# The second layer norm and the router of a vision tower, joined in rounds with four steps in flight

### What is the reference?

```python
def _layernorm(x, axis=-1, eps=1e-05):
    m = jnp.mean(x, axis=axis, keepdims=True)
    v = jnp.var(x, axis=axis, keepdims=True)
    return (x - m) / jnp.sqrt(v + eps)
...
        shared_out = _swiglu(xf @ shared_gate_up.T) @ shared_down.T
        logits = xf @ gate_w.T
        affinity = jax.nn.sigmoid(logits)
        routing_scores = affinity + expert_bias
        _, sel = jax.lax.top_k(routing_scores, TOP_K)
        sel_aff = jnp.take_along_axis(affinity, sel, axis=1)
        gating = sel_aff / (sel_aff.sum(axis=-1, keepdims=True) + 1e-09)
        combined = jnp.einsum('td,efd->tef', xf, expert_gate_up)
        hidden = _swiglu(combined)
        expert_out = jnp.einsum('tef,edf->ted', hidden, expert_down)
        sel_out = jnp.take_along_axis(expert_out, sel[:, :, None], axis=1)
        routed_out = jnp.einsum('tk,tkd->td', gating, sel_out)
        out = shared_out + routed_out
...
    h = _L0_tok_ref(x, L0_tok_W, L0_tok_b, L0_tok_cls_token, L0_tok_pos_emb)
    h = h + _L0_attn_ref(_layernorm(h, axis=-1), L0_attn_Wq, ...)
    h = h + _L0_ffn_ref(_layernorm(h, axis=-1), ...)
```

### What was edited?

The stage of the norm goes, and its work moves into the router's stage. Every engine then runs a list of rounds k = -2 to 7. In a round TensorE centres step k + 2, takes the variance and turns the roots of step k + 1, spreads the inverse of step k and takes its logits, and turns the gates of step k - 2; the other engines follow. Tiles are 384 tokens wide. Centring is one float32 product with no split of the input. The centred tile is copied into `xn` and scaled there in place; two of four squares move to GpSimd. The variance comes out replicated on 32 partitions for each span, the root is taken on all 128 x 384 values, three transposes turn the roots, VectorE inverts twelve columns of them, three transposes turn the inverses back into four rows, and one product for each span spreads a row. In the router most PSUM buffers become single, the counts of picked experts are summed in PSUM by twelve small products in place of one product and a reduction, and the copy of the three best becomes a memset of the other five. The splitting of the expert weights is laid out over the rounds.

```diff
-def norm_stage(nc, name, resid, xn, centre, mean_col, select, eye, eps, loads=()):
...
-        norm_stage(nc, "norm2", resid, xn, centre, mean_col, select, eye, eps,
-                   [(gu_raw[:, :, :], egu_t), (down_raw[:, :, :], ed_t)])
...
+            SPANS, BLOCKS = 4, 3
+            STEPS = XSTEPS
+            N = STEPS * SPANS
+            Q = XT // 128
             W = E + 8
-            STEPS = TILES // N
             CHUNKS = [0, 4, 8, 12, NE]
+            BY_POOL = (1, 3)
+            sq = sb4("sq2", [D, SPANS, XC])
+            std = sb4("std", [128, XC])
+            inv_std = sb4("inv_std2", [128, BLOCKS, SPANS])
+            inv_rows = sb4("inv_rows", [SPANS, XC])
...
+            cen_ps = ctx.enter_context(nc.psum_tensor("cen2_ps", [D, 2, 512], F32))
+            inv_ps = ctx.enter_context(nc.psum_tensor("inv2_ps", [D, 2, 512], F32))
+            var_ps = ctx.enter_context(nc.psum_tensor("var2_ps", [128, 512], F32))
+            logit_ps = ctx.enter_context(nc.psum_tensor("logit_ps", [128, 512], F32))
+            aff_ps = ctx.enter_context(nc.psum_tensor("aff_ps", [128, 512], F32))
+            gate_ps = ctx.enter_context(nc.psum_tensor("gate_ps", [128, 512], F32))
+            COUNT_AT = 256
...
+                def centring(i, c):
+                    n = i * SPANS + c
+                    after(pe, copied, n - 1)
+                    pe.matmul(cen_ps[:, n % 2, 0:XC], centre[:, :].bitcast(F32), resid[:, span(n)],
+                              start=True, stop=True).then_inc(centred, 1)
+                def variance(i):
+                    after(pe, rows_ready, i)
+                    for c in range(SPANS):
+                        pe.wait_ge(copied, i * SPANS + c + 1)
+                        if c in BY_POOL:
+                            pe.wait_ge(squared_p, i * 2 + BY_POOL.index(c) + 1)
+                        mm = pe.matmul(var_ps[32 * c:32 * c + 32, 0:XC], mean_cols[:, :], sq[:, c, :],
+                                       start=True, stop=True)
+                    mm.then_inc(var_ready, 1)
+                def turn_roots(i):
+                    pe.wait_ge(std_ready, i + 1)
+                    for b in range(BLOCKS):
+                        mm = pe.transpose(var_ps[:, bass.ts(b, 128)], std[:, bass.ts(b, 128)], eye[:, :])
+                    mm.then_inc(std_turned, 1)
+                def turn_back(i):
+                    pe.wait_ge(inv_std_ready, i + 1)
+                    for b in range(BLOCKS):
+                        mm = pe.transpose(var_ps[0:SPANS, bass.ts(b, 128)], inv_std[:, b, :], eye[:, :])
+                    mm.then_inc(turned_back, 1)
+                def spreading(i, c):
+                    n = i * SPANS + c
+                    pe.wait_ge(rows_ready, i + 1)
+                    after(pe, normed, n - 1)
+                    pe.matmul(inv_ps[:, n % 2, 0:XC], select[0:SPANS, c, :], inv_rows[:, :],
+                              start=True, stop=True).then_inc(spread, 1)
                 def logits(i):
-                    after(pe, aff_t_ready, i - 1)
+                    after(pe, aff_t_ready, i)
+                    if i == 0:
+                        pe.wait_ge(wide_ready, 1)
                     for c in range(SPANS):
-                        mm = pe.matmul(logit_ps[32 * c:32 * c + 32, i % 2, 0:XC], gw_wide[:, :],
-                                       xn[:, i * XT + c * XC:i * XT + (c + 1) * XC], start=True, stop=True)
+                        pe.wait_ge(normed, i * SPANS + c + 1)
+                        mm = pe.matmul(logit_ps[32 * c:32 * c + 32, 0:XC], gw_wide[:, :], xn[:, span(i * SPANS + c)],
+                                       start=True, stop=True)
                     mm.then_inc(logits_ready, 1)
                 def turn_affinities(i):
                     pe.wait_ge(aff_t_ready, i + 1)
-                    after(pe, picked_ready, i - 1)
+                    after(pe, picked_ready, i)
                     for b in range(BLOCKS):
-                        mm = pe.transpose(aff_ps[:, i % 2, bass.ts(b, 128)], aff_t[:, i % 2, bass.ts(b, 128)], eye[:, :])
+                        mm = pe.transpose(aff_ps[:, bass.ts(b, 128)], aff_t[:, i % 2, bass.ts(b, 128)], eye[:, :])
                     mm.then_inc(aff_ready, 1)
+                def count(i):
+                    pe.wait_ge(picked_ready, i + 1)
+                    after(pe, gate_stored, i)
+                    for q in range(Q):
+                        pe.matmul(gate_ps[0:1, COUNT_AT + i * E:COUNT_AT + i * E + E], ones[:, 0:1],
+                                  picked[:, i % 2, q, :], start=(q == 0), stop=(q == Q - 1), skip_group_check=True)
                 def turn_gates(i):
-                    pe.wait_ge(picked_ready, i + 1)
-                    after(pe, counted, i)
-                    pe.matmul(count_ps[0:1, 0:Q * E], ones[:, 0:1], picked[:, i % 2, :, :].rearrange("p q e -> p (q e)"),
-                              start=True, stop=True).then_inc(count_ready, 1)
                     pe.wait_ge(gate_ready, i + 1)
-                    after(pe, gate_stored, i - 1)
+                    after(pe, gate_stored, i)
                     by_q = gate[:, i % 2, :, :].rearrange("p q e -> p (q e)")
-                    pe.transpose(gate_ps[:, i % 2, 0:128], by_q[:, 0:128], eye[:, :])
-                    pe.transpose(gate_ps[0:64, i % 2, 128:256], by_q[:, 128:192], eye[:, :]).then_inc(gate_turned, 1)
-                pe.wait_ge(wide_ready, 1)
-                logits(0)
-                logits(1)
-                turn_affinities(0)
-                turn_affinities(1)
-                for i in range(STEPS):
-                    if i + 2 < STEPS:
-                        logits(i + 2)
-                    turn_gates(i)
-                    if i + 2 < STEPS:
-                        turn_affinities(i + 2)
+                    pe.transpose(gate_ps[:, 0:128], by_q[:, 0:128], eye[:, :])
+                    pe.transpose(gate_ps[0:64, 128:256], by_q[:, 128:192], eye[:, :]).then_inc(gate_turned, 1)
+                for k in range(-2, STEPS + 2):
+                    if has(k + 2):
+                        centring(k + 2, 0)
+                        centring(k + 2, 1)
+                    if has(k - 2):
+                        count(k - 2)
+                        turn_gates(k - 2)
+                    if has(k + 1):
+                        variance(k + 1)
+                    if has(k):
+                        spreading(k, 0)
+                        spreading(k, 1)
+                    if has(k + 1):
+                        turn_roots(k + 1)
+                    if has(k + 2):
+                        centring(k + 2, 2)
+                        centring(k + 2, 3)
+                    if has(k):
+                        spreading(k, 2)
+                        spreading(k, 3)
+                    if has(k + 1):
+                        turn_back(k + 1)
+                    if has(k):
+                        logits(k)
+                        turn_affinities(k)
...
             def _(act):
+                def tile(i, c):
+                    n = i * SPANS + c
+                    act.wait_ge(centred, n + 1)
+                    if c not in BY_POOL:
+                        after(act, var_ready, i)
+                        act.activation(sq[:, c, :], cen_ps[:, n % 2, 0:XC], ACT.Square)
+                    act.activation(xn[:, span(n)], cen_ps[:, n % 2, 0:XC], ACT.Copy).then_inc(copied, 1)
+                def root(i):
+                    act.wait_ge(var_ready, i + 1)
+                    after(act, std_turned, i)
+                    act.activation(std[:, :], var_ps[:, 0:XC], ACT.Sqrt, bias=eps[:, 0:1]).then_inc(std_ready, 1)
...
                 def high_weights(c):
                     part = slice(CHUNKS[c], CHUNKS[c + 1])
+                    if c == 0:
+                        act.wait_ge(loaded, 32)
                     act.activation(gu_hi[:, part, :], gu_raw[:, part, :], ACT.Copy)
...
-                affinities(0)
-                affinities(1)
-                for c in range(len(CHUNKS) - 1):
-                    high_weights(c)
-                for i in range(STEPS):
-                    if i + 2 < STEPS:
-                        affinities(i + 2)
-                    store_gates(i)
+                for k in range(-2, STEPS + 2):
+                    if has(k + 2):
+                        tile(k + 2, 0)
+                        tile(k + 2, 1)
+                    if has(k - 2):
+                        store_gates(k - 2)
+                    if has(k + 1):
+                        root(k + 1)
+                    if has(k + 2):
+                        tile(k + 2, 2)
+                        tile(k + 2, 3)
+                    if has(k):
+                        affinities(k)
+                    if 0 <= k < len(CHUNKS) - 1:
+                        high_weights(k)
...
             def _(pool):
+                def square(i, c):
+                    n = i * SPANS + c
```

(166 more changed lines are left out.)

### What does the profiler show before the change?

The page is one execution under the profiler, slowest core; times in us unless marked ns, Lnnn a source line. Parts: engine busy times, 40 slices in busy tenths (PEclk is TensorE's granted clock), DMA queues, the critical chain, the costliest instruction groups (busy, mean ns, idle before and its releaser), DMA issues. The chain is left out here.

```text
span 997.3 us, 24517 instructions
## 1 busy us (share of the span) xinstructions
PE 923.7 (93%) x6928; PEld 838.7 (84%) x6928; DVE 681.6 (68%) x2493; ACT 648.1 (65%) x2228; POOL 650.6 (65%) x660
## 2 busy tenths in 40 slices
PE   6999979999999999999969955998998999999997
PEld 5777859999999999999959715898998988989897
DVE  2565557777777777777735496777676786777756
ACT  1334459998999998899944433575665766656655
POOL 1454447878777878777855176677685776757655
PEclk9999989999999999999978956999999999999999
DMA  9767414333333433333220002233332333333322
GB/s 343 258 213 244 163 55 132 122 127 109 110 113 122 140 115 109 110 113 121 94 111 25 1 17 72 99 128 113 115 128 84 116 124 113 138 105 104 121 102 92
DMA packets 30635, 120.21 MB, mean 121 GB/s; under 512 B 3579, under 2 KB 15099, under 8 KB 26107
## 3 DMA queue, kind: packets, MB, share of 16 engines
q1 hardware_dynamic: 27656, 112.65, 32.9%
q10 hardware_dynamic: 2802, 5.52, 1.5%
HBM read 112.56 MB, written 5.60 MB: 118 GB/s over the span
## 5 line engine op out<-in xcount | busy, mean ns | idle before, releaser
L1345 POOL TENSOR_TENSOR hidden_lo<-hidden,hidden_hi 128x384 fp32r<-128x384 f32 x216 | 238.7, 1105 | 117.5 <-ACT hidden_hi L1456 115.9
L865 ACT ACTIVATE probs<-probs,neg_max 128x144 f32<-128x144 f32 x576 | 230.8, 405 | 2.4 <-DVE neg_max L957 2.3
L1514 DVE TENSOR_TENSOR silu<-silu,gates 128x384 f32<-128x384 f32 x192 | 128.3, 668 | 91.6 <-ACT silu L1442 59.2
L1442 ACT ACTIVATE silu<-g_ps 128x384 f32<-128x384 f32 x216 | 105.4, 488 | 85.1 <-PE g_ps L1384 83.9
L1456 ACT ACTIVATE hidden_hi<-hidden 128x384 fp32r<-128x384 f32 x216 | 113.3, 524 | 61.8 <-DVE hidden L1485 55.3
L771 PEld LDWEIGHTS attn_ps<-k_sb,y 128*128 128x128 f32 x1024 | 137.4, 192 | 7.2 <-issue 0.4
L771 PE MATMUL attn_ps<-k_sb,y 128*128 128x144 f32 x1024 | 142.8, 288 | 0.0
L707 POOL TENSOR_TENSOR probs<-probs,inv_sum 128x1152 f32<-128x1152 f32 x64 | 135.2, 2112 | 0.0
L957 DVE CUSTOM_DVE_ANT_0 probs<-attn_ps,bias 128x144 f32<-128x144 f32 x512 | 126.9, 299 | 11.6 <-PE attn_ps L771 10.9
L1485 DVE TENSOR_TENSOR hidden<-silu,u_ps 128x384 f32<-128x384 f32 x216 | 119.5, 553 | 14.4 <-PE u_ps L1384 2.6
L865 ACT ACTIVATION_READ_ACCUMULATOR probs<-probs,neg_max 128x1 f32 x576 | 109.8, 191 | 0.0
(11 more groups left out here) (196 smaller groups left out, 2147.2 us busy)
## 6 DMA issues: line engine op xcount, KB each, us to landing
bias<-cb_dram SPq DMA_DIRECT2D x32, 1152.0 KB
gates<-gates_dram SPq DMA_DIRECT2D x48, 768.0 KB, 4.1
patches<-xp SPq DMA_DIRECT2D x32, 858.0 KB, 4.5
bias_rest<-cb_dram SPq DMA_DIRECT2D x64, 72.0 KB
out<-resid ACTq DMA_DIRECT2D x6, 768.0 KB, 4.4
gu_raw<-egu_t SPq DMA_DIRECT2D x1, 2176.0 KB, 8.2
down_raw<-ed_t SPq DMA_DIRECT2D x1, 1088.0 KB, 10.4
cb_dram<-cb_sb SPq DMA_DIRECT2D x64, 4.5 KB
```

The costliest lines, as they stand in the source:

```text
L865: a = act.activation(probs[:, par, m, t, :], probs[:, par, m, t, :], ACT.Exp, bias=neg_max[:, par, m, t:t + 1], scale=-1.0, accum_out=row_ ...
L1345: pool.tensor_tensor(hidden_lo[:, s, :], hidden[:, s % 2, :], hidden_hi[:, s, :].bitcast(F32), ALU.subtract).then_inc(hidden_split, 1)
L1514: dve.tensor_tensor(silu[:, s % 2, :], silu[:, s % 2, :], gates[:, bass.ds(b + s * XC, XC)], ALU.mult).then_inc(gates_free if last else ga ...
```

### How fast was the old version?

| what | value |
|---|---|
| median of 3 runs | 1003.19 us (999.9 to 1003.66) |
| the profiled execution, its own time | 999.09 us |
| its span in the profile | 997.3 us |
| mean granted TensorE clock | 0.959 of full speed |
| first instruction of the norm stage (VectorE) | at 515.41 us |
| first instruction of the router on VectorE | at 570.32 us |
| last inverse of a step of the router | starts at 603.18 us |
| first instruction of the expert stage | at 608.92 us |

### What was expected?

Rounds were bounded by TensorE's work and the dependency chain, each near 10 us. Opening 14, six rounds averaging 9.8 and last pick 4.6 make 77.4; with 5.7 tail, 83 against 93.5 us, so 993 us (981 to 1009).

### Did it help?

The kernel now needs 1.7% more time.

The changed kernel takes 1017.59 us (median of 4 runs, 1016.35 to 1018.87) against 1001.55 us for the kernel before (median of 4). The ratio is 1.0173, with a 95% interval of 1.0142 to 1.0203: slower by 1.7%. The profiled execution took 1018.46 us, its span is 1016.6 us, and the mean granted clock of TensorE is 0.949.

What follows compares the result with a forecast made beforehand.

Steps and rivals of the forecast that it cites:

- likeliest case: Whole kernel: norm and router merged into joint rounds make it faster, 993 us, with a chance of 0.66.
- The way to the other side: Merged rounds: waits idle TensorE, clock 0.50 for about half, those grow some 8 us each, near 1018 us; slower 0.21.
- two table loads a round, but they can be issued ahead of its waits: ScalarE in each merged round: two table loads gained, claimed issuable ahead of its waits; no time was given for them.
- TensorE's sum: TensorE per merged round: centring and spreading 5.6 us, variance and logits 1 each, transposes 1.5, counts about 1: 10 us.
- The sum of the stretch: Norm plus router stretch: 14 us opening, six rounds averaging 9.8, 4.6 last pick, 5.7 tail: 83 us against 93.5.
- the 9.8 us on average: Merged stage: the average length forecast for each of the six rounds between the opening rounds and the last pick.
- What the stretch loses, the kernel loses: Norm and router stretch of 93.5 us: nothing else runs there, so its whole saving was to reach the kernel time.

### Why was the prediction wrong?

The prediction was 993 us (981 to 1009), faster; 1017.59 us was measured. Its likeliest case failed. The way to the other side that it named, waits that bring the clock to 0.50, with about 1018 us, is the mechanism that was measured, but being slower at all was given a chance of 0.21 only. That its time comes so near is in part luck. It let half of the rounds grow by 8 us each. In the trace, set against the kernel with a second buffer for the squares, two rounds are 6.2 us longer, one is 2.6 us longer, and the opening, up to the first turn of the affinities, 6.3 us; against the kernel before, 5.6 us more stand in the expert stage, which it took to be unchanged.

**The main cause** is TensorE's clock, brought down in each round by a wait for ScalarE. In each of the three middle rounds of the changed kernel TensorE idles until the root is there, for 1.84 us in the first and 2.15 us in the next two; soon after, its granted clock falls from 1.00 to 0.50, and the rounds take 14.11, 16.90 and 16.88 us. With products of no use put into these waits and into those of the opening, and nothing else changed, the clock stayed at 1.00 in these rounds, the last two took 12.69 us each, and the kernel 1004.73 us in place of 1017.59. With the wait all but taken away by a second buffer for the squares these two took 10.69 us each and the kernel 998.07 us. The Trainium skill's page "TensorE: Matmul & The Clock Gate", section "HAM oscillation — how this bites in real kernels", tells of a kernel in which a wait in every pass of a loop makes each next pass start at the lower clock. The trace here agrees in that 1.00 and 0.50 come in turn in each of the three middle rounds; it differs in that the clock is still 1.00 when work begins again behind the wait (580 to 581 us) and falls about 1 us later (0.60 on average from 581 to 582).

**The step that failed** was the one on ScalarE: "two table loads a round, but they can be issued ahead of its waits". The load for the root could not be early, because ScalarE was held at the square of step k + 2 until the variance of step k + 1 had read the single buffer of squares. Square, two copies, two copies of gates, the load (1.28 us) and the root then ran one behind the other, 3.5 us, of which TensorE could fill only 1.55 us, with its spreading. The wait stood in the diff: the square waits for `var_ready` of the step before, and the order of ScalarE's list puts that square ahead of the root. It was counted as free. With the second buffer the load still runs each round, and TensorE's wait on the root is 0.2 us on average over the three rounds: the load was not the trouble, its place was.

**TensorE's sum, 10 us of work in a round, was right at the full clock**: with two square buffers it is busy for 9.96 us in each of the two rounds of 10.69 in which the clock stands at 1.00. In the changed kernel the same work takes 14.1 us of 16.9, since the clock averages 0.70.

**The sum of the stretch** was put at 83 us from 93.5. With two square buffers it is 86.9, so about two thirds of that gain are in the design, and it lost them to the wait and the clock: 108.0 us in the changed kernel. The opening lost 6.3 us of it: 25.5 us, with waits of 3.33 and 0.42 us for the root, against 19.2 us. The closing rounds, part of the 9.8 us on average, were put too low as well: they take 11.5 and 11.9 us in the changed kernel and stay at 11.6 and 11.9 with two square buffers. There TensorE's longest wait is for VectorE's scaling products, which stand behind the picks in VectorE's list (0.7 to 1.4 us), and the clock averages 0.65 and 0.50 in the changed kernel, 0.75 and 0.50 with two square buffers. What would mend these rounds was not tried.

**"What the stretch loses, the kernel loses" missed a term.** The expert stage, untouched in the source, took 394.0 us in place of 388.4. With instructions that wait for nothing added to four engines, so that its code begins where it began before, it took 388.0 us, and the kernel with two square buffers went to 994.03 us, 0.6% faster than before. So the place of the code is the likely source of these 5.6 us, of the 19.3 us by which the profiled span grew; the stage was timed in one execution of each kernel, and the added waits were not tried in the changed kernel itself. That the fetching of code is behind it was not shown. The Trainium skill's page "Runtime: NRT & Kernel Launch", section "Instruction fetch mechanics", says that a taken branch to code that is not at hand makes the engine wait for a fetch. The expert stage does branch over each expert that no token picked, but no run here shows such a fetch.

### What carries over to other kernels?

When engines are chained in rounds, look for each single buffer whose reader belongs to the step before: an engine that works its list in order holds everything behind that write, a table load and a root among it. A wait of 2.15 us on TensorE cost 6.2 us of a round here, as it brought the lower clock along; so reckon every wait in a dense round twice, once as itself and once as a round at 0.50. And before a gain in one stage is called lost or won, time the stages behind it too: their code has moved.

### What did the hardware show that was not expected?

Work of no use made the kernel faster: 38 products of 128 columns in TensorE's waits saved 13 us (1017.59 to 1004.73).

In the three middle rounds the fall of the clock comes after the wait that goes before it, and on busy work: in the last of them in the changed kernel the clock is 1.00 in the 4 us (575 to 579) in which the wait begins, and 0.50 in 4 us soon after (583 to 587) in which TensorE is busy for all of them. So the slow products stand at another place than the wait that is to blame. It is not always so: in the opening, where the wait was 3.33 us, the clock fell before the wait was over (0.58 on average from 523 to 524 us, with TensorE idle until 524.01). Nor does the length of the wait alone tell: a wait of 0.42 us for the root in the opening and one of 0.39 us with two square buffers were followed by a fall too.

With fifty-three instructions of no effect added on four engines ahead of it, the expert stage was 4.7 us shorter (392.8 to 388.0, one execution of each kernel).
